# A spectral step's transposes moved from TensorE to VectorE blocks and DMA

**Profiler page.** How to read it: one execution, slowest core, us unless ns; L and a number is a source line. 1 busy time by engine, 2 the same in 40 slices (tenths; PEclk the granted TensorE clock), 3 DMA queues, 4 the chain that set the end, 5 groups by cost and what they waited for, 6 DMA issues and landing times.

```text
span 552.5 us, 6747 instructions
## 1 busy us (share of the span) xinstructions
PE 541.7 (98%) x2444; PEld 448.0 (81%) x2444; DVE 502.9 (91%) x538; ACT 445.3 (81%) x548; POOL 50.7 (9%) x26
## 2 busy tenths in 40 slices
PE   6999999999999999999999999999999999999995
PEld 4877888888888888888888888788888888888885
DVE  5989999899897899998888888998999999999997
ACT  6989988878876997767777777879888879889675
POOL 0000000000000000500000000221121020220353
PEclk9999999999999999999999999999999999999999
DMA  8999999999999999999999999999999999997022
GB/s 335 418 419 417 421 420 418 418 420 421 418 420 421 421 421 422 420 422 420 422 419 422 415 421 415 422 361 340 361 403 415 400 356 413 387 369 283 0 75 78
DMA packets 32481, 208.21 MB, mean 377 GB/s; under 512 B 3520, under 2 KB 4416, under 8 KB 8256
## 3 DMA queue, kind: packets, MB, share of 16 engines
q1 hardware_dynamic: 31728, 206.53, 91.9%
q10 hardware_dynamic: 720, 1.25, 0.6%
HBM read 205.67 MB, written 2.10 MB: 376 GB/s over the span
## 4 chain that ended last, share of the span: by engine, by line
PE 97%; issue 1%; DMA 1%; DVE 0%; ACT 0%; POOLq 0%; POOL 0%; ACTq 0%; DVEq 0%
PE bank L450 21%; PE bank L441 21%; PE bank L444 21%; PE bank L410 10%; PE bank L401 10%; PE bank L406 10%; PE bank L492 1%; PE bank L500 1%; DMA nodes<-in_x_dram 1%; PE bank L421 0%; PE bank L425 0%; PE bank L422 0%; PE bank L464 0%; POOLq L90 0%; ACT high L250 0%
## 5 line engine op out<-in xcount | busy, mean ns | idle before, releaser
L574 DVE TENSOR_TENSOR low<-raw,high 128x2048 fp32r<-128x2048 f32 (+1 forms) x264 | 441.0, 1708 | 35.9 <-ACT high L250 14.4
L254 ACT ACTIVATE high<-raw 128x2048 fp32r<-128x2048 f32 x128 | 242.6, 1915 | 54.6 <-PE bank L450 54.1
L250 ACT ACTIVATE high<-raw 128x512 fp32r<-128x512 f32 (+1 forms) x136 | 136.0, 1001 | 23.8 <-DMA raw<-in_adj_dram 23.6
L450 PE MATMUL bank<-low,stat_high 128*128 128x512 f32 x508 | 137.4, 392 | 0.0
L441 PE MATMUL bank<-high,stat_low 128*128 128x512 f32 x508 | 136.2, 390 | 0.0
L444 PE MATMUL bank<-high,stat_high 128*128 128x512 f32 x508 | 135.9, 389 | 0.0
L444 PEld LDWEIGHTS bank<-high,stat_high 128*128 128x128 f32 x508 | 95.4, 188 | 20.1
L441 PEld LDWEIGHTS bank<-high,stat_low 128*128 128x128 f32 x508 | 95.2, 188 | 19.8
L450 PEld LDWEIGHTS bank<-low,stat_high 128*128 128x128 f32 x508 | 94.3, 188 | 18.7
L401 PE MATMUL bank<-high,stat_high 128*128 128x512 f32 x248 | 79.3, 394 | 5.0 <-ACT high L250 5.0
L410 PE MATMUL bank<-low,stat_high 128*128 128x512 f32 x248 | 79.3, 394 | 0.0
(11 more groups left out here) (62 smaller groups left out, 137.6 us busy)
## 6 DMA issues: line engine op xcount, KB each, us to landing
raw<-in_adj_t_dram SPq DMA_DIRECT2D x128, 1024.0 KB, 11.8
raw<-in_adj_dram SPq DMA_DIRECT2D x61, 1024.0 KB, 21.6
nodes<-in_x_dram SPq DMA_DIRECT2D x2, 1024.0 KB, 13.3
nodes<-in_x_dram SPq DMA_DIRECT2D x7, 256.0 KB, 21.5
out_dram<-nodes SPq DMA_DIRECT2D x7, 256.0 KB, 2.0
raw<-in_adj_dram SPq DMA_DIRECT2D x3, 512.0 KB, 8.0
raw<-in_adj_dram SPq DMA_DIRECT2D x2, 256.0 KB, 3.4
raw<-in_adj_dram ACTq DMA_DIRECT2D x2, 256.0 KB, 5.2
```

What stands on the lines that cost most here:

```text
L250: act.activation(high[u % HIGHS][:, cols], raw[u % RAWS][:, cols], ACT.Copy, accum_out=row_parts[:, tile:tile + 1, h * HALF_BANKS + p])\
L254: act.activation(high[u % HIGHS][:, cols], raw[u % RAWS][:, cols], ACT.Copy)\
L450: mm = pe.matmul(psum[k][:, :], s_high[:, m, :], a_low[:, cols], start=False, stop=(g == GROUPS - 1 and m == GROUP - 1))
L574: dve.tensor_tensor(low[u % LOWS][:, cols], raw[u % RAWS][:, cols], high[u % HIGHS][:, cols].bitcast(fp32), ALU.subtract).then_inc(low_rea ...
```

**Old kernel.**

| | before |
|---|---|
| median of three runs | 554.63 us (554.25 to 554.84) |
| the profiled execution's own time | 554.34 us |
| its span in the profile | 552.5 us |
| TensorE busy | 541.7 us, 98% |
| VectorE busy | 502.9 us, 91% |
| ScalarE busy | 445.3 us, 81% |
| moved by transfers | 208.21 MB, 377 GB/s mean |

**Computes.**

```python
# x: 4096 x 128, adj: 4096 x 4096, float32
def _L0_gnn_ref(x, evals, evecs, t):          # evecs is adj
    x_spec = jnp.einsum('nk,nc->kc', evecs, x)
    coefs = jnp.exp(-evals * jnp.clip(t[0], 1e-08, None))[:, None]
    return jnp.einsum('nk,kc->nc', evecs, coefs * x_spec)

def _L1_gnn_ref(x, adj, W, b):
    # d = rowsum(adj) ** -0.5, infinities replaced by 0
    h = (d[:, None] * adj * d[None, :]) @ x
    return h @ W.T + b

x = _layernorm(x + _L0_gnn_ref(x, evals, adj, t))
x = _layernorm(x + _L1_gnn_ref(x, adj, W, b))
```

**Change tried.** Of the eight banks at the first boundary only two are still evacuated by ScalarE and turned by TensorE. The other six are read by VectorE straight from PSUM with a transpose in 32x32 blocks into `nodes`; 32 transfers between places in on-chip memory, each with a 32x128 block column of three banks, put the blocks in their right places in `evac`; and VectorE multiplies them by `coefs` into `nodes` twelve and more units later. Two things move in pass 0: the loads of x for groups 2 and 3, and ScalarE's split of them, come some units later. At the second boundary one ScalarE split is placed later, and around the first one the splits of both engines stand in the new order.

```diff
@@ -60,6 +64,9 @@
     HALF = GROUP // 2
     HALF_BANK = BANK // 2
     LAST_TILE = TILES - GROUP
+    TURNED = 2
+    BLOCK = 32
+    QUADS = P // BLOCK
     LAST_BANKS = [0, 4, 2, 3]
 
     order = [(g, k) for g in range(GROUPS - 2) for k in range(BANKS)]
...
@@ -101,7 +108,7 @@
         stat_low = [sb(f"stat_low{s}", [P, GROUP, C], fp32r) for s in range(STATS)]
         nodes = sb("nodes", [P, TILES, C])
         scaled = sb("scaled", [P, GROUP, C])
-        evac = [sb(f"evac{s}", [P, BANK]) for s in range(EVACS)]
+        evac = sb("evac", [P, EVACS, BANK])
...
@@ -174,6 +183,13 @@
 
         block = ctx.enter_context(nc.Block())
 
+        def turn_number(c):
+
+            return c if c < TURNED else c - BANKS + TURNED
+
+        def evac_of(c):
+            return evac[:, turn_number(c) % EVACS, :]
+
         def tiles_of(g):
             return slice(g * GROUP, (g + 1) * GROUP)
 
...
@@ -201,6 +217,17 @@
                     cols = part(p, loads(u))
                     sp.dma_start(raw[u % RAWS][:, cols], source[:, cols]).then_inc(raw_loaded[u % RAWS][p], 16)
 
+            def move_blocks(g, a):
+                sp.wait_ge(blocks_turned, g + EVACS - TURNED)
+                sp.wait_ge(turned, TURNED)
+                if g > TURNED:
+                    sp.wait_ge(bank_read, g)
+                for q in range(QUADS):
+                    rows = nodes[q * BLOCK:(q + 1) * BLOCK, g * GROUP:(g + EVACS) * GROUP, :]
+                    sp.dma_start(evac[a * BLOCK:(a + 1) * BLOCK, :, q * P:(q + 1) * P],
+                                 rows.rearrange("r (z m) c -> r z (m c)", z=EVACS)[:, :, a * P:(a + 1) * P])\
+                        .then_inc(blocks_moved, 16)
+
             def reload_x(h):
                 sp.wait_ge(stat_ready, GROUPS + (h + 1) * GROUPS // HALVES)
                 groups = slice(h * GROUPS // HALVES, (h + 1) * GROUPS // HALVES)
...
@@ -211,10 +238,14 @@
                 if u in range(HALVES, BANKS, HALVES):
                     m = u // HALVES
                     sp.dma_start(nodes[:, m, :], x[0:P, m * C:(m + 1) * C]).then_inc(x_tile_loaded[m], 16)
-                if u < PASS and u % BANKS == (BANKS - 1 if u < BANKS else 4) and u // BANKS + 1 < GROUPS:
+                if u < PASS and u % BANKS == (BANKS - 1 if u < QUARTERED else 4) and u // BANKS + 1 < GROUPS:
                     load_x(u // BANKS + 1)
                 if u == SMALL:
                     sp.dma_start(small_sb[:, :], small).then_inc(small_loaded, 16)
+                if u - PASS in range(RAWS + 1, RAWS + 1 + QUADS):
+                    move_blocks(TURNED, u - PASS - RAWS - 1)
+                if u - PASS in range(RAWS + 15, RAWS + 15 + QUADS):
+                    move_blocks(TURNED + EVACS, u - PASS - RAWS - 15)
                 if u == PASS + LAST:
                     reload_x(0)
                 if u == PASS + LAST + RAWS:
...
@@ -276,20 +307,20 @@
                     act.wait_ge(products_done, ends[k] + 1)
                 elif pas == 1:
                     act.wait_ge(products_done, PASS + LAST + k + 1)
-                elif k % HALF_BANKS == HALF_BANKS - 1:
-                    act.wait_ge(products_done, PASS - HALVES + k // HALF_BANKS + 1)
                 else:
-                    act.wait_ge(bank_done, k - k // HALF_BANKS + 1)
-                if c >= EVACS:
-                    act.wait_ge(turned, c - EVACS + 1)
-                act.activation(evac[c % EVACS][:, :], psum[k][:, :], ACT.Copy).then_inc(evacuated, 1)
+                    act.wait_ge(bank_done, k + 1)
+                if c == BANKS:
+                    act.wait_ge(bank_read, BANKS)
+                if turn_number(c) >= EVACS:
+                    act.wait_ge(turned, turn_number(c) - EVACS + 1)
+                act.activation(evac_of(c), psum[k][:, :], ACT.Copy).then_inc(evacuated, 1)
 
...
@@ -324,21 +355,14 @@
                 if u == SMALL + 5:
                     act.wait_ge(decay_step, 2)
                     act.activation(coefs[:, :], decay[:, :], ACT.Exp).then_inc(coefs_ready, 1)
-                if u % BANKS == (6 if u < BANKS else 5) and u // BANKS + 1 < GROUPS:
+                if u % BANKS == (6 if u < QUARTERED else 5) and u // BANKS + 1 < GROUPS:
                     stat_high_part(u // BANKS + 1)
 
             split_high(PASS)
-            evacuate(0)
-            evacuate(1)
-            evacuate(2)
+            for k in range(TURNED):
+                evacuate(k)
             stat_high_part(GROUPS)
-            evacuate(3)
-            evacuate(4)
-            evacuate(5)
-            split_high(PASS + 1)
-            evacuate(6)
-            evacuate(7)
-            for u in range(PASS + 2, PASS + LAST + HIGHS):
+            for u in range(PASS + 1, PASS + LAST + HIGHS):
                 split_high(u)
                 if u % BANKS == 5 and u // BANKS + 1 < 2 * GROUPS:
                     stat_high_part(u // BANKS + 1)
...
@@ -349,7 +373,9 @@
                     scale(0)
                 if k == 5:
                     normalise(0).then_inc(normed, 1)
-                split_high(PASS + LAST + HIGHS + k)
+                if k != 3:
+                    split_high(PASS + LAST + HIGHS + k - (k > 3))
+            split_high(2 * PASS + HIGHS - 1)
             for u in range(2 * PASS + HIGHS, ends[0] + HIGHS):
                 split_high(u)
                 g = (u - 2 * PASS) // BANKS + 1
...
@@ -431,7 +457,9 @@
                 G = pas * GROUPS + g
                 if k == 0:
                     pe.wait_ge(stat_ready, G + 1)
-                if g == 0:
+                if g == 0 and pas == 1 and k >= TURNED:
+                    pe.wait_ge(blocks_turned, k - TURNED + 1)
+                elif g == 0:
                     pe.wait_ge(bank_read, (pas - 1) * BANKS + k + 1)
                 s_high, s_low = stat_high[G % STATS], stat_low[G % STATS]
                 a_high, a_low = high[u % HIGHS], low[u % LOWS]
...
@@ -486,33 +514,28 @@
 
             def turn(c):
                 k = c % BANKS
-                pe.wait_ge(evacuated, c + 1)
+                pe.wait_ge(evacuated, turn_number(c) + 1)
                 for m in range(GROUP):
                     cols = slice(m * P, (m + 1) * P)
-                    mm = pe.transpose(psum[k][:, cols], evac[c % EVACS][:, cols], identity[:, :])
+                    mm = pe.transpose(psum[k][:, cols], evac_of(c)[:, cols], identity[:, :])
                 mm.then_inc(turned, 1)
 
...
             pe.wait_ge(constants_ready, 4)
             for u in range(PASS - HALVES):
                 row_products(u)
-            last_row_bank(0)
-            last_row_bank(1)
-            for k in range(2, BANKS):
+            for k in range(BANKS):
                 last_row_bank(k)
-                turn(k - 2)
-            bank_products(PASS)
-            turn(6)
-            bank_products(PASS + 1)
-            turn(7)
-            for u in range(PASS + 2, PASS + LAST):
+                if k in range(2, 2 + TURNED):
+                    turn(k - 2)
+            for u in range(PASS, PASS + LAST):
                 bank_products(u)
 
             bank_products(PASS + LAST)
...
@@ -589,15 +612,32 @@
                 dve.tensor_tensor(stat_low[0][:, m, :], nodes[:, m, :], stat_high[0][:, m, :].bitcast(fp32),
                                   ALU.subtract).then_inc(stat_ready if m == GROUP - 1 else first_stat_ready, 1)
 
+            def turn_blocks(k):
+                if k % HALF_BANKS == HALF_BANKS - 1:
+                    dve.wait_ge(products_done, PASS - HALVES + k // HALF_BANKS + 1)
+                else:
+                    dve.wait_ge(bank_done, k - k // HALF_BANKS + 1)
+                dve.transpose(nodes[:, tiles_of(k), :].rearrange("p m c -> p (m c)"),
+                              psum[k].rearrange("p (m a r) -> p a m r", m=GROUP, a=QUADS)).then_inc(blocks_turned, 1)
+
             def read_spectrum(k):
-                dve.wait_ge(turned, k + 1)
-                dve.tensor_tensor(nodes[:, tiles_of(k), :], group_tiles(psum[k][:, :]), per_tile(coefs, k), ALU.mult)\
-                    .then_inc(bank_read, 1)
+                rows = nodes[:, tiles_of(k), :]
+                if k < TURNED:
+                    dve.wait_ge(turned, k + 1)
+                    dve.tensor_tensor(rows, group_tiles(psum[k][:, :]), per_tile(coefs, k), ALU.mult)\
+                        .then_inc(bank_read, 1)
+                else:
+                    batch, z = divmod(k - TURNED, EVACS)
+                    dve.wait_ge(blocks_moved, 16 * QUADS * QUADS * (batch + 1))
+                    dve.tensor_tensor(rows.rearrange("p m (q s) -> p q m s", q=QUADS),
+                                      evac[:, z, :].rearrange("p (q m s) -> p q m s", q=QUADS, m=GROUP),
+                                      coefs[:, tiles_of(k)].unsqueeze(1).unsqueeze(3)
+                                      .broadcast_to([P, QUADS, GROUP, BLOCK]), ALU.mult).then_inc(bank_read, 1)
 
...
@@ -688,20 +728,22 @@
 
             dve.wait_ge(coefs_ready, 1)
```

(50 more changed lines are left out.)

**Effect.** Slower: a run takes 1.2% more time than it did.

| | before | after |
|---|---|---|
| median | 554.25 us (6 runs, 554.02 to 554.84) | 561.43 us (6 runs, 558.21 to 563.64) |
| ratio to before | | 1.0122, 95% interval 1.0107 to 1.0136 |
| the profiled execution's own time | 554.34 us | 562.07 us |
| its span | 552.5 us | 560.2 us |
| its mean granted clock | 0.998 | 0.992 |

A forecast was written before the change was run, and what follows sets the result against it. The prediction took TensorE to bound the kernel at the first boundary: six turns removed save 2.8 us, with transposes hidden and no stall expected from the moves. It forecast 552.1 us, range 551.2 to 554.7.

The forecast's parts named there:

- The turns taken from TensorE: At the first boundary, a turn costs TensorE about 0.46 us; removing six takes 2.8 us off the path setting the end.
- VectorE's block transposes: At the first boundary, six at an estimated 0.7 us each; hidden up to 0.78 us, at 1.0 us costing 1.3 us.
- the late reads: VectorE's six later reads come in pass 1 where VectorE gains 0.43 us a unit on TensorE.
- The price of the moves: 32 transfers, 1.6 MB, on a full queue: 3.7 us at full rate, 11 us at a third; no TensorE stall expected.
- The size of the pieces: The moves' 512-byte pieces might go so slowly that loads and the first batch come late, TensorE standing some 5 us.
- How much lead there was, and what needed it: ScalarE stands some three units ahead of TensorE; the moves' time, spread over thirty units, is repaid at about 0.2 us each.
- The way to the other side: Slow pieces delay loads and first batch, VectorE waits, TensorE stands some 5 us: about 557 us; slower had chance 0.14.
- The later x loads and split in pass 0: In pass 0 they should move nothing, since TensorE shows no gap there.

**Why the prediction was wrong.**

**The turns taken from TensorE: right.** Forecast were 6 x 0.46 = 2.8 us. The trace shows TensorE 2.78 us ahead of the kernel before from the fourth to the twenty-sixth unit of pass 1. Waiting for late loads then took all of it back.

**VectorE's block transposes: right.** Estimated at 0.7 us, they took 0.68 to 0.72 us each. VectorE was to finish the low part of pass 1's third unit at about 190.1 us and TensorE to ask for it at 190.7; it was finished at about 189.5 and asked for at 190.8. TensorE didn't wait for VectorE at the first boundary, nor for the late reads. With the 32 transfers taken out and all of VectorE's work kept, the kernel took 550.33 us against 554.29 us of before in the same session.

**The price of the moves: the step that failed.** The prediction put the 32 transfers at 3.7 us of transfer time at full rate and at 11 us at a third of it, and said that the lead of the loads would bear this with no stall of TensorE. It priced the moves' own bytes alone and put what they do to the loads beside them at nothing. Measured is about 17 us of load time. In the three ten-microsecond windows about the first batch the queue moved 316, 269 and 382 GB/s, about the second 377, 274 and 334, where it had moved 421. That is 5.7 MB less, 13.6 us at 421 GB/s, and the moves' own 1.6 MB are 3.7 us more. The moves' packets account for about 7.5 us, which lies within the prediction's bounds; the rest, some 10 us, is the loads' packets that became longer, a term the prediction doesn't have.

**The main cause is that each transfer goes to 32 partitions only, amid a stream of loads that needs all the transfer engines.** The loads' 8 KB packets took 479 ns instead of 314 ns while the first batch was in the queue, and TensorE ran out of loads. With the same bytes in the same number of 512-byte pieces, but 24 transfers over all 128 partitions, the kernel took 551.15 us, the loads' packets 324 ns, and the rate stayed at 393 GB/s or more. With pieces three times as long but 32 partitions each it took 559.61 us; reading from device memory but still writing to 32 partitions, 560.62 us. So the narrow destination is worth about 10 us. The size of the pieces, which the prediction named as the danger, is worth about 1.8 us if anything (561.43 against 559.61 us, each kernel's runs spreading over 4.5 us or more). This case's rates (269 GB/s with 32 partitions, 406 GB/s with 128 in the same window) point the way of that rule; no run here looks at a port itself, so why a narrow transfer slows the others is not shown. Nor was a transfer narrow at its source alone tried.

**How much lead there was, and what needed it: also wrong.** The prediction counted ScalarE as three units ahead of TensorE and expected the debt to be repaid at 0.2 us a unit. It was not repaid in time. The queue had no spare rate to catch up with: it already ran without rest in the kernel before. By slices of 13.8 us, from the span's start, it moved 415 GB/s or more from the second slice to the twenty-sixth, up to about 359 us, and only then less.

```profile
GB/s 335 418 419 417 421 420 418 418 420 421 418 420 421 421 421 422 420 422 420 422 419 422 415 421 415 422 361 340 361 403 415 400 356 413 387 369 283 0 75 78
```

Loads that the moves had put back therefore stayed behind their places in the kernel before, and TensorE paid where it needed data furthest ahead. During the second batch and just behind it ScalarE waited 1.5 to 2.6 us for each of five loads, and TensorE lost 3.7 us. The larger loss came eighty microseconds later. The 0.2 us a unit by which the loads outrun TensorE give some 6 us over the 28 units between, an estimate from the prediction's own figure, against a debt of 17. At the second boundary ScalarE has the splits of five further units in its list ahead of the evacuation of the first bank, so TensorE's turn needs the load of the fifth unit ahead to have landed. It hadn't: TensorE stood 5.2 us, then ran part of two windows at a granted clock of 0.82 and 0.84 of full speed, between the levels of 1.2 and 2.4 GHz, and was 7.1 us later by two units on. With ScalarE's evacuations placed two splits earlier the stop vanished, and 6.4 us were lost within seven units all the same, at ScalarE's wait for statistics and what followed from it; the total was 562.13 us. That edit brought the statistics forward too, so whether the evacuation's place alone would have helped is not shown.

**The way to the other side** was named, small pieces going slowly and loads coming late, and put at 557 us. Slower had a chance of 0.14 and is what occurred, but VectorE's wait for the first batch, on which that figure rested, was only 1.4 us and cost TensorE nothing; the loss came from the loads.

**The sum.** -2.8 us for the turns, -0.35 us for the later split at the second boundary, +3.7 us after the second batch, +7.1 us at the second boundary: +7.7 us, which is the difference of the spans. That the moves suffice for this was shown from both sides: added to the kernel before they made it 560.32 us, and taken out of the changed one they left 550.33 us. They cost 6.0 us in the one and 11.1 us in the other. With the moves in, both kernels stand within 0.2 us of each other from unit 94 to unit 121: that fits loads which set TensorE's place there, so that the 2.8 us freed from turns were worth nothing beside the moves.

**The later x loads and split in pass 0** were expected to move nothing; in the changed kernel's profile TensorE began the last full unit of pass 0 within 0.1 us of its place before. Over eight profiles that place lay at 175.5 to 176.4 us with the later loads and at 176.3 and 176.9 us without, so a gain of some tenths may be there; it wasn't isolated.

**What to carry to other kernels.**

When a queue runs full, price an added transfer by what it does to the others in it, and look at the number of partitions that it writes before the size of its pieces. Count what it does to its neighbours, not its own bytes alone. A lead of the loads is not one number: look for the place that needs data furthest ahead, such as an evacuation that stands behind splits in an in-order list, and compare the debt with the lead there. A queue that never rests before that place has no spare rate to catch up with. A gain of a few microseconds on the bounding engine is easily smaller than what a rearrangement by transfer costs a saturated stream.

**What the runs showed of the hardware.**

- Transfers to 32 partitions slow the other packets of a full queue: 8 KB loads took 479 ns on average for 314 ns, at a share of the engines above 1.0. Tripling the pieces' length (482 ns) or reading from device memory (486 ns) changed nothing of note; writing to 128 partitions brought 324 ns.
- A 512-byte piece took 39 to 41 ns when moved to 32 partitions and 27 ns when spread over 128.
- A transpose in 32x32 blocks of a 128x512 float32 bank, read by VectorE from PSUM in a permuted order, took 0.68 to 0.72 us, as much as a plain read with a multiply (0.65 to 0.69 us).
- A stop of TensorE of 5.2 us was followed by a granted clock of 0.82 and 0.84 in two windows of 10 us and by four products in 2.05 us for 1.18 us. Stops of up to 0.97 us between 250 and 265 us were followed by none that the windows show (1.00). With the evacuations placed earlier, a stop of 1.9 us, over at 359.1 us, was followed by 0.67 from 360 to 365 us.
